# Rows of x and of the normalized input rebuilt on chip from the transposed copy, in a graph layer with a routed feed-forward stage

### Which function is being tuned?

```python
xn = layernorm(x)
agg = segment_sum(edge_weight * xn[src], dst)          # over the edges
gnn = relu(((1 + eps) * xn + agg) @ W1.T + b1) @ W2.T + b2
mix = attention_mix(xn)          # logmap, 1x1 convolution, batch norm, relu, linear attention, w_res, expmap
x   = x + gnn + mix              # x2
x3  = layernorm(x)
w   = x3 @ wr + br               # routing weight of each row
sel = the 6249 rows with the largest w
ffn[sel] = (gelu(x3[sel] @ w1 + b1) @ w2 + b2) * w[sel]
return x + (x3 + ffn)            # ffn is 0 for the rows that are not selected
```

### What does the change do?

The first stage keeps each row's mean, standard deviation and the inverse of the scale that h0T carries. In the main loop TensorE turns the next step's rows back from h0T, into the free half of the bank that takes the support rows, and ScalarE scales them to rows of xn. The rows of x are replaced by xn times the standard deviation; the mean, which the second layer norm removes, is added at the end. The pairs are not stored: only the sum goes to the output, both tiles of a step in one store. For each row two numbers (a mean and a scale) are stored once, in token_dram. The last stage gathers rows of the output and these two numbers, and VectorE computes x3 from them before TensorE turns it.

```diff
@@ norm_vector, in each of 14 groups
+                v.tensor_copy(node_mean[:, bass.ds(g * G, G)], mv[:, :, 0])
...
+                v.tensor_copy(node_std[:, bass.ds(g * G, G)], t[:, 1])
...
+                dve.wait_ge(s0_ready, g + 1)
+                v.tensor_copy(node_inv[:, bass.ds(g * G, G)], s0)
@@ main_sync
-            def load_xn(i, h):
-                after(sp, sup_ready, i * 2 + (h - 1))
-                sp.dma_start(xnin[h], row_range(xn_dram, i * (2 * P) + h * P, P)).then_inc(xnin_landed[h], 16)
-
-            def load_x(j, h, n=P):
-                after(sp, out_ready, j * 2)
-                sp.dma_start(xin[h][:n], row_range(x, j * (2 * P) + h * P, n)).then_inc(xin_landed[h], 16)
-
-            def store(j, h, n=P):
-                sp.wait_ge(out_ready, j * 2 + (h + 1))
-                sp.dma_start(row_range(pair_dram, j * (2 * P) + h * P, P), pair[h].rearrange("p a d -> p (a d)")
-                             ).then_inc(pair_stored[h], 16)
-                sp.dma_start(row_range(out, j * (2 * P) + h * P, n), pair[h][:n, 0]).then_inc(base_stored[h], 16)
+            def store(j):
+                sp.wait_ge(out_ready, 2 * j + 2)
+                if j < NS - 1:
+                    sp.dma_start(out[2 * j * P:2 * (j + 1) * P].rearrange("(t p) d -> p t d", p=P), base
+                                 ).then_inc(base_stored, 16)
...
+            sp.dma_start(token_dram.rearrange("(t p) k -> p t k", p=P), token[:, :, :]).then_inc(token_stored, 16)
@@ main_scalar
+            def take_row(i, h, turned):
+                s.activation(xn_row[i % 2][h], turned, ACT.Copy, scale=node_inv[:, 2 * i + h:2 * i + h + 1]
+                             ).then_inc(row_ready, 1)
+
             def tail_supT(j, h):
...
                              ACT.Copy).then_inc(supT_ready, 1)
+                if j + 1 < NS:
+                    take_row(j + 1, h, banks[SUP_BANK[h]][:, D:2 * D])
@@ main_vector
             def take_sup(i, h):
                 dve.wait_ge(agg_done, i * 2 + (h + 1))
-                dve.wait_ge(xnin_landed[h], i * 16 + 16)
+                dve.wait_ge(row_ready, i * 2 + (h + 1))
...
-                v.scalar_tensor_tensor(sup[h], xnin[h], eps1_col, agg[h][:, 0:D], ALU.mult, ALU.add
+                v.scalar_tensor_tensor(sup[h], xn_row[i % 2][h], eps1_col, agg[h][:, 0:D], ALU.mult, ALU.add
...
-                v.tensor_tensor(u_row, xin[h], banks[W2_BANK[h]][:, 0:D], ALU.add).then_inc(w2_read, 1)
+                v.scalar_tensor_tensor(u_row, xn_row[j % 2][h], node_std[:, t:t + 1], banks[W2_BANK[h]][:, 0:D],
+                                       ALU.mult, ALU.add).then_inc(w2_read, 1)
...
-                link(v.tensor_tensor(pair[h][:, 0], x2b[h], pair[h][:, 1], ALU.add))
+                link(v.scalar_tensor_tensor(base[:, h], x2b[h], node_mean[:, t:t + 1], x3[:, h], ALU.add, ALU.add))
@@ main_tensor
+            def turn_row(i, h, to):
+                t = 2 * i + h
+                for c in range(C):
+                    ins = te.transpose(to[:, c * P:(c + 1) * P], h0T[:, c, t * P:(t + 1) * P], ident[:, :])
+                return ins
+
             def tail_supT(j, h):
                 pe.wait_ge(sup_ready, j * 2 + (h + 1))
                 pe.wait_ge(ft_read if h else outT_ready, j * 2 + 2)
+                if j + 1 < NS:
+                    turn_row(j + 1, h, banks[SUP_BANK[h]][:, D:2 * D])
                 for c in range(C):
                     ins = te.transpose(banks[SUP_BANK[h]][:, c * P:(c + 1) * P], sup[h][:, c * P:(c + 1) * P], ident[:, :])
@@ ffn_pool, gather
-                        out=pairs[f][j].rearrange("p a d -> p (a d)"), out_offset=None, in_=pair_dram[:, :],
+                        out=pairs[f][j][:, 0], out_offset=None, in_=out[:, :],
+                        in_offset=bass.IndirectOffsetOnAxis(ap=gather_id[f][:, j:j + 1], axis=0)
+                    ).then_inc(pair_landed[f], 16)
+                    nc.gpsimd.indirect_dma_start(
+                        out=sel_mk[f][:, j], out_offset=None, in_=token_dram[:, :],
                         in_offset=bass.IndirectOffsetOnAxis(ap=gather_id[f][:, j:j + 1], axis=0)
                     ).then_inc(pair_landed[f], 16)
@@ ffn_vector, weigh
+                for j in range(2):
+                    ins = v.tensor_scalar(pairs[f][j][:, 1], pairs[f][j][:, 0], sel_mk[f][:, j, 0:1], sel_mk[f][:, j, 1:2],
+                                          ALU.subtract, ALU.mult)
+                ins.then_inc(normed, 1)
@@ ffn_tensor, turn
-                pe.wait_ge(pair_landed[f], g * 16 + (32 - 16 * f))
+                pe.wait_ge(normed, g + 1)
```

More of the change, by code:

```diff
@@ L78, in build @@
         xn_dram = dram("xn_dram", (NT * P, D))
-        pair_dram = dram("pair_dram", (NT * P, 2 * D))
+        token_dram = dram("token_dram", (NT * P, 2))
         tile_ends_dram = dram("tile_ends_dram", (2, EC, P))
@@ L114, in build @@
         h0_sums = sb("h0_sums", [P, C, NT])
+        node_mean = sb("node_mean", [P, NT])
+        node_std = sb("node_std", [P, NT])
+        node_inv = sb("node_inv", [P, NT])
+        out_mv = sb("out_mv", [P, NT, 2])
+        out_y = sb("out_y", [P, NT])
+        token = sb("token", [P, NT, 2])
         route_w = sb("route_w", [P, NT])
@@ L548, in bn_vector @@
             link(v.tensor_reduce(mean, h0_sums[:, :, :], AX_X, ALU.add))
+            v.tensor_scalar(node_inv[:, :], node_inv[:, :], 1e-30, None, ALU.max)
             v.tensor_scalar(mean, mean, 1.0 / N, None, ALU.mult)
@@ L563, in bn_vector @@
             link(v.tensor_copy(hm, banks[4][:, 8:8 + QC]))
+            v.reciprocal(node_inv[:, :], node_inv[:, :])
             link(v.tensor_tensor(t1, hm, hm, ALU.mult))
@@ L593, in bn_tensor @@
             ins.then_inc(stat_done, 1)
-        xin = [view(work, D * h, D) for h in range(2)]
-        xnin = [view(work, 512 + D * h, D) for h in range(2)]
+        xn_row = [[view(work, 512 * turn + D * h, D) for h in range(2)] for turn in range(2)]
         h2T = view(work, 1024, QC, 2 * P)
@@ L611, in build @@
         x2b = [view(work, 7424 + D * h, D) for h in range(2)]
-        pair = [view(work, 7936, 2, D), view(work, 10176, 2, D)]
+        base = view(work, 7936, 2, D)
+        x3 = view(work, 10176, 2, D)
         sq_ts = view(work, 8448, QC * P).bitcast(BF16)
@@ L629, in build, with tail_mv, tail_y @@
         n4sq, n4_y, n4_t, n4, e4, f4 = (pair_s[:, 2 * q:2 * q + 2] for q in range(6))
-        tail_mv = view(pair_s, 16, 2, 2)
-        tail_var, tail_y, tail_t, tail_acc = (pair_s[:, 20 + 2 * q:22 + 2 * q] for q in range(4))
+        tail_var, tail_t, tail_acc = (pair_s[:, 20 + 2 * q:22 + 2 * q] for q in range(3))
+        def tail_mv(j):
+            return out_mv[:, 2 * j:2 * j + 2]
+        def tail_y(j):
+            return out_y[:, 2 * j:2 * j + 2]
         f_col = [f4[:, h:h + 1] for h in range(2)]
@@ L653, in build @@
         out_ready = sem("out_ready")
[L654 to L657, removed]
+        first_turned, row_ready = sem("first_turned"), sem("row_ready")
+        base_stored = sem("base_stored")
         mix_link, tail_link = sem("mix_link"), sem("tail_link")
@@ L678, in main_sync @@
         def main_sync(sp):
-            def load_xn(i, h):
-                after(sp, sup_ready, i * 2 + (h - 1))
-                sp.dma_start(xnin[h], row_range(xn_dram, i * (2 * P) + h * P, P)).then_inc(xnin_landed[h], 16)
-            def load_x(j, h, n=P):
-                after(sp, out_ready, j * 2)
-                sp.dma_start(xin[h][:n], row_range(x, j * (2 * P) + h * P, n)).then_inc(xin_landed[h], 16)
-            def store(j, h, n=P):
-                sp.wait_ge(out_ready, j * 2 + (h + 1))
-                sp.dma_start(row_range(pair_dram, j * (2 * P) + h * P, P), pair[h].rearrange("p a d -> p (a d)")
-                             ).then_inc(pair_stored[h], 16)
-                sp.dma_start(row_range(out, j * (2 * P) + h * P, n), pair[h][:n, 0]).then_inc(base_stored[h], 16)
+            def store(j):
[3 more added lines that the diff above has]
+                                 ).then_inc(base_stored, 16)
+                else:
+                    sp.dma_start(out[(NT - 2) * P:(NT - 1) * P], base[:, 0]).then_inc(base_stored, 16)
+                    sp.dma_start(out[(NT - 1) * P:N], base[:LAST, 1]).then_inc(base_stored, 16)
             def load_window(t):
@@ L702, in main_sync @@
                 load_window(t)
[L703 to L711, removed]
+            for i in range(1, NS):
                 if i + 1 < NS:
@@ L714, in step @@
                     load_window(2 * i + 3)
[L715 to L723, removed]
+                store(i - 1)
+            store(NS - 1)
+            sp.wait_ge(token_ready, 1)
+            sp.dma_start(token_dram.rearrange("(t p) k -> p t k", p=P), token[:, :, :]).then_inc(token_stored, 16)
         def main_pool(pool):
@@ L826, in tail_var_seed @@
                 link(s.activation(tail_t, tail_var, ACT.Ln))
```

(49 more changed lines are left out.)

### Where does the old version spend its time?

One profiled execution on the slowest core, in us unless ns is written; L12 is line 12 of the kernel. 1 busy time (PEld: TensorE's weight loads), 2 busy tenths in 40 slices (PEclk: granted clock), 3 DMA queues, 4 the chain that ended last, 5 costly groups with the idle time before them and its releaser, 6 DMA issues.

```text
span 3574.2 us, 41900 instructions
## 1 busy us (share of the span) xinstructions
PE 2730.1 (76%) x11618; PEld 2222.7 (62%) x11618; DVE 1815.9 (51%) x6217; ACT 1338.3 (37%) x3456; POOL 1831.7 (51%) x1958
## 2 busy tenths in 40 slices
PE   5666677777777878777777777787877777399997
PEld 4555565666665656565666666565656666288886
DVE  6634655555555646455555555464645555631111
ACT  4623443434343434343443434343434444012222
POOL 0046656565656565565656565656556565012222
PEclk9878888788888888787878888888878787679999
DMA  6423333333434333333334333433333333111111
GB/s 195 145 69 102 110 99 110 98 116 96 116 93 116 98 113 100 108 110 97 112 99 116 95 116 94 116 99 112 102 105 111 96 113 98 52 30 48 49 53 40
DMA packets 192822, 352.64 MB, mean 99 GB/s; under 512 B 52836, under 2 KB 118010, under 8 KB 192516
## 3 DMA queue, kind: packets, MB, share of 16 engines
q0 software_dynamic: 91568, 253.11, 25.3%
q1 hardware_dynamic: 95974, 92.52, 8.0%
q10 hardware_dynamic: 5072, 4.57, 0.4%
HBM read 292.30 MB, written 57.75 MB: 98 GB/s over the span
## 4 chain that ended last, share of the span: by engine, by line
PE 30%; another core or an unknown queue 21%; DVE 19%; ACT 16%; issue 10%; DMA 3%; POOL 1%; ACTq 0%; DVEq 0%; POOLq 0%
PE bank L1181 5%; DVE sel L918 5%; PE qkv L1580 5%; PE bank L1091 4%; PE qkv L1131 4%; ACT work L778 3%; PE bank L1183 3%; ACT work L847 3%; DMA resident<-pair_dram,resident 2%; PE qkv L1130 2%; ACT work L776 2%; PE bank L1378 1%; ACT work L801 1%; PE bank L1155 1%
## 5 line engine op out<-in xcount | busy, mean ns | idle before, releaser
L759 POOL DMA_INDIRECT msg<-xn_dram,window x1764 | 1722.1, 976 | 1223.2 <-PE bank L1091 575.2
L1091 PE MATMUL bank<-msg,sel 128*128 128x256 f32 x3528 | 963.7, 403 | 152.0 <-issue 149.5
L1091 PEld LDWEIGHTS bank<-msg,sel 128*128 128x128 f32 x3528 | 679.7, 203 | 299.4 <-issue 217.0
L918 DVE TENSOR_SCALAR sel<-iota,window_dst,window 128x128 f32<-128x128 f32 x1764 | 520.8, 355 | 8.0 <-PE bank L1213 0.7
L334 DVE TENSOR_TENSOR work<-work 128x2 f32<-128x2 f32 (+2 forms) x309 | 49.2, 159 | 662.9 <-ACT work L784 470.4
L847 ACT ACTIVATE work<-bank,cols 128x256 f32<-128x256 f32 x294 | 144.1, 557 | 634.3 <-remote 596.2
L1131 PE MATMUL qkv<-mixW,work 128*128 128x128 f32 x1176 | 355.2, 405 | 0.0
L1155 PE MATMUL bank<-wresT,work 128*128 128x256 f32 x784 | 204.2, 405 | 159.8 <-issue 127.5
L1131 PEld LDWEIGHTS qkv<-mixW,work 128*128 128x128 f32 x1176 | 311.6, 324 | 8.7 <-issue 8.7
L776 ACT ACTIVATE work<-qkv 128x768 bf16<-128x768 f32 x98 | 79.4, 810 | 606.3 <-PE qkv L1131 321.0
L1181 PE MATMUL bank<-w2T,work 128*128 128x256 f32 x392 | 191.6, 640 | 139.1 <-ACT work L839 112.7
(11 more groups left out here) (260 smaller groups left out, 4011.1 us busy)
## 6 DMA issues: line engine op xcount, KB each, us to landing
msg<-xn_dram,window POOLq DMA_INDIRECT x1764
pair_dram<-work SPq DMA_DIRECT2D x98, 256.0 KB
xn_dram<-work SPq DMA_DIRECT2D x14, 896.0 KB, 7.7
work<-xn_dram SPq DMA_DIRECT2D x98, 128.0 KB
work<-in_x SPq DMA_DIRECT2D x97, 128.0 KB
out<-work SPq DMA_DIRECT2D x97, 128.0 KB
work<-in_x SPq DMA_DIRECT2D x13, 896.0 KB, 5.9
window<-in_edges SPq DMA_DIRECT2D x98, 27.0 KB
```

Source lines behind the costliest of these rows:

```text
L759: nc.gpsimd.indirect_dma_start(out=msg[q][:, :], out_offset=None, in_=xn_dram[:, :], in_offset=bass.IndirectOffsetOnAxis(ap=window[t % WIN ...
L918: v.tensor_scalar(sel[k % RING][:, :], iota[:, :], window_dst[b][:, k % SLOTS:k % SLOTS + 1], window[b][:, k % SLOTS, 2:3].bitcast(F32), A ...
L1091: te.matmul(agg[h][:, 0:D], sel[q][:, :], msg[q][:, :], start=(k % SLOTS == 0), stop=False, skip_group_check=True).then_inc(slot_used, 1)
```

### How long did it take before?

| what | value |
|---|---|
| median of 3 runs | 3570.5 us |
| profiled execution, its own time | 3576.36 us |
| its span | 3574.2 us |
| TensorE busy | 2730.1 us, 76% |
| VectorE busy | 1815.9 us, 51% |
| ScalarE busy | 1338.3 us, 37% |
| GpSimd busy | 1831.7 us, 51% |
| read from DRAM, written | 292.30 MB, 57.75 MB |
| mean granted clock of TensorE | 0.834 of full speed |

### Did it help?

The edit cost 1.9% of the run time.

The changed kernel takes 3643.68 us (median of 9 runs, 3622.3 to 3651.33); the kernel before, run beside it, 3571.51 us (10 runs). The ratio is 1.0192, with a 95% interval of 1.0174 to 1.021: slower by 72 us.

A forecast was written before the change was run, and what follows sets the result against it. It took the main loop to wait on a TensorE bank without known releaser, and the last stage on its gather-to-transpose path. 3570.5 - 98 + 59 + 77 + 20 + 2 (first-stage statistics) = 3630 us, between 3480 and 3730.

The forecast's parts named there:

- The last stage: Last stage, 25 groups: last landing some 2.3 us later plus two normalizations of 0.475 us, 3.2 us a group, 77 us.
- The clock: Last stage: longer idle of TensorE may lower its clock there, counted as 20 us.
- The traffic of the main loop: Main loop: four loads and two pair stores fewer a step give back 2 us a step, 98 us; link not shown.
- the row that it named: Main loop, 1548 to 1550 us: DMA engines 0.87 busy at 285 GB/s while every compute engine idles.
- the rival that the whole unexplained wait was theirs: Main loop: loads and stores cause ScalarE's wait; 4.5 us a step, 220 us back, near 3500 us; faster given 0.32.
- The four transposes a step: Main loop, TensorE, before the support rows' transposes: 0.36 us each, 1.2 us a step on the path, 59 us.
- The wrong terms of the main loop: Main loop: 98 us given back by removed traffic, 59 us added by the transposes.

### Why was the prediction right, and which of its terms were not?

Slower, and about by how much, was right: 3630 us was forecast, 3643.68 us measured, inside the range. The cause is the one that the forecast gave for the last stage: GpSimd issues two more gathers in every group there, for the two numbers per row that replace the stored normalized rows. With these gathers alone left out, and all else kept, the kernel's ratio to the kernel before falls from 1.0192 to 1.0026, 59 of the 72 us (the second ratio from another chip), and the last stage from 472.5 to 407.7 us.

Point by point:

- **The last stage, forecast at 77 us and 20 us for the clock: right in kind, too large.** The stage took 405.0 us and takes 472.5 us, 67.5 us more. The forecast counted a landing 2.3 us later and 0.95 us of normalization in each of 25 groups. In one group of the trace the landing comes 1.5 us later (6.29 us after the first gather of the group, where it was 4.83): the two gathers put 2.5 us more between the first issue and the last, but the last one lands 2.5 us after its start where the gather of 2 KB rows took 3.5 us. The normalization takes 0.79 us. That is 2.2 us in this group instead of 3.2, and 2.0 us in the mean of the 25, by TensorE's wait (26.2 us before, 76.5 us after). With the normalization alone left out the stage took 440.6 us. A gather of 8 bytes a row holds GpSimd as long as one of 1 KB, 0.95 us. On the fixed part of a transfer the page "DMA: Bandwidth & Descriptors" of the Trainium skill, section "Anatomy of one DMA — SWDGE (gpsimd) path", says that about 2.0 us of a DMA do not depend on its size; the 2.5 us from the start of the 8-byte gather to VectorE's start, its issue included, agree in kind.
- **The clock: right that it falls, as a part of those 67.5 us.** In some groups TensorE's granted clock drops to 0.50, the lower of its two levels (1.2 and 2.4 GHz), while it waits some 3 us for its operand (2.95 us in the group below), and stays there as the product starts; two stretches of that group show it. The busy time of the first transposes and of the product behind them grew by 22.9 us over the stage, TensorE's wait by 50.3 us; together that is more than the 67.5 us, and what makes up the difference is not shown.
- **The traffic of the main loop, forecast to give back 98 us: wrong, it gives back nothing.** This step rested on a coincidence, full DMA engines in the stretch in which the engines idle, and the forecast said that it could not show the link. In the row that it named GpSimd was not idle: it was issuing gathers for 1.63 of the 2.00 us. With the loads gone and the four transposes added, but all stores kept, the ratio is 1.0017 (0.9999 to 1.0035). With the stores gone too, and the last stage brought back to 407.7 us by leaving out the extra gathers, it is 1.0026, of which those 2.7 us of the stage are 0.0008. Neither loads nor stores show, and the rival that the whole unexplained wait was theirs (220 us) falls too. The idle stretch was there after the change as well, with DMA engines 0.22 to 0.62 busy.
- **The four transposes a step, forecast at 59 us: wrong, they cost nothing in sum.** Added to the kernel before, with nothing taken away, they give a ratio of 0.9999 (0.9978 to 1.002). They stand where the forecast put them, in front of the transposes of the support rows, and the step does not become longer by them. Whether they fall into idle time or are paid back is open: with them TensorE's granted clock over the kernel was 0.856 to 0.861, without them 0.842 to 0.851, and no run separates the two.
- **What sets a step instead: the gathers of the messages, by a path that is not shown.** With every second one left out the kernel before took 2714.96 us instead of 3556.02 (one run each), 841 us less for 864 gathers, and the waits without a known releaser, 21% of its chain, were gone. TensorE is then busy for 1469 of 1600 us, so the saving is no price of a single gather. GpSimd issues a gather every 1.25 us where it does not wait (timeline of the kernel before, below), 45 us for the 36 of a step of 58 us, but it waits some 12 us a step for free buffers (499.9 us in 41 steps), so the issue alone does not fill a step. The page "Perfetto Trace Analysis" of the Trainium skill, section "What "DMA-bound" means", names the issuing engine's track, solid with DMA instructions, as a bound of its own beside the DMA engines; here the track is solid in stretches only, and no run proves that bound.
- **By the trace, what the engines wait for there is not the landing of messages.** From 500 to 2900 us of the kernel before each gather begins at least 10.0 us before TensorE's first matmul on its message, and the landings that the trace has recorded come 2.3 to 4.8 us after the gather's start. What comes late is the news of TensorE's own work. In the step below the gather of message 29 begins at 1525.57 us and its matmuls at 1542.18 us (the first two of the twelve, which end by 1542.8 us); the gather that takes over their buffer begins at 1552.39 us only, after a wait. From 500 to 2000 us, 300 of 832 intervals between the recorded semaphore updates that free these buffers are under 0.1 us, though by their records no two of the matmuls that send them end less than 0.43 us apart: the updates are held back and arrive together. With half of the gathers it was 31 of 1140 intervals. Why the updates are held back, whether by the issue of the gathers or by their traffic, no run shows.

The wrong terms of the main loop came to -39 us where some +6 us was measured (the ratio of 1.0017, whose interval includes no change), and the last stage was forecast 30 us too long, so the sum was near. The direction and the cause in the last stage were understood; that the sum lies 14 us from the measured time is luck, two errors that cancel.

GpSimd in the main loop of the kernel before, as a group and in one step (the gather of message 29, three that follow each other at 1.25 us, and the one that takes over the buffer of message 29), and TensorE's matmuls of messages 29 to 34:

```profile
L759 POOL DMA_INDIRECT msg<-xn_dram,window x1489 | 1450.9, 974 | 948.4 <-PE bank L1091 499.9 <-issue 355.4 <-remote 93.1
```

```profile
1525.57 0.95 POOL L759 DMA_INDIRECT msg<-xn_dram,window  x1 [0.30 <-PE bank L1091]
...
1539.99 0.95 POOL L759 DMA_INDIRECT msg<-xn_dram,window  x1 [0.30 <-issue]
1541.24 0.94 POOL L759 DMA_INDIRECT msg<-xn_dram,window  x1 [0.30 <-issue]
1542.49 0.95 POOL L759 DMA_INDIRECT msg<-xn_dram,window  x1 [0.30 <-issue]
...
1552.39 0.94 POOL L759 DMA_INDIRECT msg<-xn_dram,window  x1 [2.46 <-remote]
```

```profile
1542.18 2.75 PE L1091 MATMUL bank<-msg,sel 128*128 128x256 f32 x12
```

TensorE's first transposes of one group of the last stage after the change, and two stretches around them; in these TensorE's busy time is the first number after the length, its granted clock the third from the end:

```profile
3565.84 1.12 PE L1591 MATMUL bank<-ident,resident 128*128 128x128 f32 x4 [2.95 <-DVE resident L1537]
```

```profile
3564.00:3566.00 2.00, 0.16 (x1) 0.17 (x2) 0.92 (x3) 0.00 (x0) 1.70 (x2) 0.80 0.20 66
3566.00:3568.00 2.00, 2.00 (x7) 1.76 (x8) 0.91 (x5) 0.60 (x1) 0.31 (x1) 0.50 0.19 66
```

### What carries over to other kernels?

A gather's price on the issuing engine was one of count here, not of bytes: before a stored row is replaced by a smaller one and a few numbers beside it, see whether the numbers can travel in the same row (not tried here), and whether the gather's landing is the last to arrive where it is used. Full DMA engines beside idle compute engines are not yet a cause; taking away each kind of transfer by itself tells which of them matters. Where gathers set the length of a loop, taking away other traffic or adding some work on TensorE may both move nothing, and that an engine waits "for the gathers" is still to be checked against when their data landed.

### What did the runs show of the hardware that was not expected?

- The time that GpSimd is held by an indirect gather of 128 rows hardly depends on the row's size: in the mean of the last stage 0.955 us for 8 bytes, 0.961 us for 1 KB and 0.966 us for 2 KB, with 0.30 us to the next.
- While GpSimd issued many gathers, other engines saw TensorE's work long after its records. In a step after the change its transposes of the output rows end at 1536.1 us in the trace, and the ScalarE instruction that waits for them begins at 1547.49 us, with an unknown releaser in between. In the kernel before, TensorE's semaphore updates came in bursts (300 of 832 intervals under 0.1 us), and with half of the message gathers left out they hardly did (31 of 1140), nor was an unknown releaser left in the chain (0%, where it was 21%). What holds the updates back no run shows.
